# An eight-stage two-layer network on one core: one product moved from GpSimd to DVE, clears on ScalarE, loads one stage ahead

### What does this kernel compute?

```python
causal_kern = ALPHA * density[:, :, Sq - 1:] * window          # a table by distance, per head
scores = jnp.take(causal_kern, jnp.maximum(doff, 0), axis=-1)
scores = scores + qm[..., :, None] + km[..., None, :]
scores = scores + MIX * jnp.einsum('bhic,bhjc->bhij', qc, kc) / math.sqrt(CR)
scores = jnp.where(causal, scores, -1000000000.0)
attn = jax.nn.softmax(scores, axis=-1)
ctx = jnp.einsum('bhij,bhjd->bhid', attn, v)
return _ln(h + ffn, ln2_g, ln2_b)    # h = _ln(x + ctx @ out_w), ffn = gelu(h @ w1) @ w2
```

### What does the change do?

In every third bank of the first attention core DVE, not GpSimd, multiplies the third head. The rows of the score operands that must be zero are cleared by ScalarE, mostly inside the projection loop, instead of by DVE and ScalarE ahead of it. The table stage's constants and the mask are loaded during the projection; the constant rows of the operands are filled during the table stage. The first attention of layer 1 loads its first keys, queries and ceiling during its projection. Both output stages load the first two groups of sums and denominators at once and take reciprocals of these alone, with the rest following, and the loops of the layer-1 output are unrolled with the divisors one group ahead. Waits for weights move behind the first layer normalisation in both projections.

```diff
+    def by_vector(g):
+
+        return g % 3 == 1
+
+    def products(g):
+
+        late = sum(by_vector(i) for i in range(g))
+        return g * ADDED - late, late
+
...
-        mask = sb("mask", [P, 2 * P], BF16)
...
-            sp.dma_start(mask[:], D["later_key"]).then_inc(const_in, 16)
...
-                for j, heads in ((0, 2), (2, 1)):
+                for j, heads in ((0, 2),) if by_vector(g) else ((0, 2), (2, 1)):
...
-                pe.wait_ge(multiplied, (g + 1) * ADDED)
+                early, late = products(g + 1)
+                pe.wait_ge(multiplied, early)
+                if late:
+                    pe.wait_ge(multiplied_late, late)
                 pe.wait_ge(f_done, g + 1)
...
+            def multiply(g):
+
+                j = ADDED - 1
+                dve.wait_ge(e_done, (g + 1) * ADDED)
+                n = g // NB * STEPS + g % NB * QUAD + j
+                es, t = table_of(dve, n, e[:, (g * QUAD + j) % E_SLOTS, :])
+                nc.vector.tensor_tensor(es, es, t, ALU.mult).then_inc(multiplied_late, 1)
...
+                if n % QUAD == 0 and n and by_vector(n // QUAD - 1):
+                    multiply(n // QUAD - 1)
+            if by_vector(QUADS * NB - 1):
+                multiply(QUADS * NB - 1)
...
+TABLE_LOADS = 9
+
+
+def load_table_weights(sp, D, T):
+    for name, src in (("fp", "L0_attn_a_fp"), ("pos", "positions"), ("win", "window"), ("amps", "L0_attn_a_ampsT"), ("gmw", "L0_attn_a_gmw"),
+                      ("gmb", "L0_attn_a_gmb"), ("basis", "L0_attn_a_basis"), ("spread", "spread"), ("mask", "later_key")):
+        sp.dma_start(T[name][:], D[src]).then_inc(T["t_in"], 16)
...
-def clear_stack(nc, x, rows):
-
-    n = rows.shape[0]
-    zeros = x[P - n:P, 0:GROUP_BLOCKS, :].rearrange("p k d -> p (k d)")
+def clear_stack(nc, x, rows, first=0, n=STACKS * 4):
+
+    height = rows.shape[0]
+    zeros = x[P - height:P, 0:GROUP_BLOCKS, :].rearrange("p k d -> p (k d)")
     words = rows.rearrange("p s j t -> p (s j t)").bitcast(F32).rearrange("p (a t) -> p a t", t=GROUP)
-    return nc.scalar.activation(words, zeros.unsqueeze(1).broadcast_to([n, words.shape[1], GROUP]), ACT.Copy)
...
+            load_table_weights(sp, D, T)
             load_l0_ffn(sp, D, C)
-            sp.wait_ge(cleared, 1)
-            fill_stacks(sp, D, qs, ks, filled)
...
-            clear_stack(nc, x, ks[64:P]).then_inc(cleared, 1)
-            act.wait_ge(w_in, 16 * NW)
...
+                    for rows in ((qs[64:P],), (qs[32:64], ks[32:64]))[par]:
+                        clear_stack(nc, x, rows, b * STACKS, STACKS)
...
-            for dst, name in ((fp, "L0_attn_a_fp"), (pos, "positions"), (win, "window"), (amps, "L0_attn_a_ampsT"),
-                              (gmw, "L0_attn_a_gmw"), (gmb, "L0_attn_a_gmb"), (basis, "L0_attn_a_basis"), (spread, "spread")):
-                sp.dma_start(dst[:], D[name]).then_inc(w_in, 16)
+            sp.wait_ge(T["t_in"], 16 * TABLE_LOADS)
+            fill_stacks(sp, D, qs, ks, filled)
...
-            for dst, name in ((ow, "out_w"), (w1, "ffn_w1"), (b1, "ffn_b1"), (b2, "ffn_b2")):
+            def sums(g):
+                b, par = g // 2, g % 2
+                t = slice((1 - par) * GROUP, (2 - par) * GROUP)
+                sp.dma_start(dn[:, par, :], den[b * 16:(b + 1) * 16, t]).then_inc(cg_in[par], 16)
+                sp.dma_start(cg[:, par, :], cx[b * DIM:(b + 1) * DIM, t]).then_inc(cg_in[par], 16)
+
+            sums(0)
+            sums(1)
+            sp.dma_start(sel[:], D["spread"]).then_inc(p_in, 16)
+            sp.dma_start(ow[:], D["L0_attn_a_out_w"]).then_inc(p_in, 16)
+            sp.dma_start(ob[:], D["L0_attn_a_out_b"].broadcast_to([P, DIM])).then_inc(p_in, 16)
+            flat = den.rearrange("r (c t) -> (r c) t", t=GROUP)
+            sp.dma_start(dall[:], flat).then_inc(D_in, 16)
+            for dst, name in ((w1, "ffn_w1"), (b1, "ffn_b1"), (b2, "ffn_b2")):
                 sp.dma_start(dst[:], D[f"L0_attn_a_{name}"]).then_inc(w_in, 16)
             sp.dma_start(w2[:], D["L0_attn_a_ffn_w2"].rearrange("(t p) n -> p t n", p=P)).then_inc(w_in, 16)
-            sp.dma_start(sel[:], D["spread"]).then_inc(w_in, 16)
-            for dst, name in ((ob, "out_b"), (g1, "ln1_g"), (c1, "ln1_b"), (g2, "ln2_g"), (c2, "ln2_b")):
+            for dst, name in ((g1, "ln1_g"), (c1, "ln1_b"), (g2, "ln2_g"), (c2, "ln2_b")):
                 sp.dma_start(dst[:], D[f"L0_attn_a_{name}"].broadcast_to([P, DIM])).then_inc(w_in, 16)
-            flat = den.rearrange("r (c t) -> (r c) t", t=GROUP)
-            sp.dma_start(dall[:], flat).then_inc(D_in, 16)
-            sp.wait_ge(rd_done, 1)
+            for par in (0, 1):
+                sp.wait_ge(cg_in[par], 32)
+            sp.wait_ge(rd_done, 3)
             sp.dma_start(flat, dall[:]).then_inc(D_in, 16)
             sp.wait_ge(D_in, 32)
-            for g in range(GROUPS):
-                b, par = g // 2, g % 2
...
+            for par in (0, 1):
+                dve.wait_ge(cg_in[par], 32)
+                nc.vector.reciprocal(dn[:, par, :], dn[:, par, :]).then_inc(rd_done, 1)
+            take_sums(0)
             dve.wait_ge(D_in, 16)
             nc.vector.reciprocal(dall[:], dall[:]).then_inc(rd_done, 1)
+            dve.wait_ge(p_in, 48)
             dve.wait_ge(w_in, 16 * NW)
-            take_sums(0)
...
+            def ahead(sp, j):
+                if j == 0:
+                    sp.dma_start(ceiling[:], D["causal_ceiling"]).then_inc(ceiling_in, 16)
+                load_head(sp, qs, ks, dram, 0, 0, j, loaded0)
+
+            l1a_project(nc, D, x, C, f"{tag}p", v_all, dram, ahead)
+            attention_columns(nc, D, C, f"{tag}a", dram, v_all, cx, den, qs, ks, ceiling, loaded0, ceiling_in)
...
+                    if 3 <= g <= 6:
+                        for p in (0, 1):
+                            sp.wait_ge(sent[p], 16 * SENDS * 2)
+                        ahead(sp, g - 3)
...
-            load(0, 0)
...
+            def take_sums(g):
+
+                dve.wait_ge(cg_in[g % 2], (g // 2 + 1) * 32)
+                dve.wait_ge(c_done, g + 1)
+                if g >= 2:
+                    dve.wait_ge(y_done, g - 1)
+                nc.vector.tensor_tensor(cT[:, g % 2, :], cg[:, g % 2, :], pC[g % 2][:], ALU.mult).then_inc(c_in, 1)
+
+            def add(g):
+                xs = x[:, (g + 1) * GROUP_BLOCKS:(g + 2) * GROUP_BLOCKS, :]
+                dve.wait_ge(y_done, g + 1)
+                nc.vector.tensor_tensor(xs, xs, pY[g % 2][:].rearrange("p (k d) -> p k d", d=DIM), ALU.add).then_inc(x_done, 1)
+
+            for par in (0, 1):
+                dve.wait_ge(cg_in[par], 32)
+                nc.vector.reciprocal(dn[:, par, :], dn[:, par, :]).then_inc(rd_done, 1)
+            take_sums(0)
             dve.wait_ge(D_in, 16)
             nc.vector.reciprocal(dall[:], dall[:]).then_inc(rd_done, 1)
-            with dve.Fori(0, BATCH) as b:
-                for par in (0, 1):
-                    g = b * 2 + par
-                    dve.wait_ge(cg_in[par], (b + 1) * 32)
-                    dve.wait_ge(c_done, g + 1)
-                    nc.vector.tensor_tensor(cT[:, par, :], cg[:, par, :], pC[par][:], ALU.mult).then_inc(c_in, 1)
-                    xs = x[:, bass.ds((g + 1) * GROUP_BLOCKS, GROUP_BLOCKS), :]
-                    dve.wait_ge(y_done, g + 1)
...
-                    sp.wait_ge(loaded, 66)
-
-                @block.scalar
-                def _(act):
-                    act.wait_ge(padded, 1)
-                    clear_stack(nc, x, ks[32:64])
+                    sp.wait_ge(loaded, 67)
...
-                    nc.vector.memset(qs[32:64], 0.0)
-                    nc.vector.memset(qs[64:P], 0.0)
```

More of the change, by code:

```diff
@@ L1025, in load_stack, with attention_two_pass @@
         sp.dma_start(dst[lo:lo + 3, slot], singles[b, :, h0:h0 + 4, :]).then_inc(ready, 16)
-def attention_two_pass(nc, C, D, tag, qs, ks, qd, kd, qm, km, table, rows, v_all, cx, den):
+def attention_two_pass(nc, C, D, tag, qs, ks, qd, kd, qm, km, table, rows, v_all, cx, den, mask):
     HEADS, HD, QUAD, U = 64, 8, 4, SEQ // P
@@ L1095, in attention_two_pass @@
             ("hi_ready", "rest_ready", "mid_ready", "rows_ready", "rows_out"))
-        s2_done, e_done, multiplied, added, f_done, pv_done, o_out = (sem(n) for n in
-            ("s2_done", "e_done", "multiplied", "added", "f_done", "pv_done", "o_out"))
+        s2_done, e_done, multiplied, multiplied_late, added, f_done, pv_done, o_out = (sem(n) for n in
+            ("s2_done", "e_done", "multiplied", "multiplied_late", "added", "f_done", "pv_done", "o_out"))
         block = ctx.enter_context(nc.Block())
@@ L1422, in l0_attn_a @@
             qs, ks = (inner.enter_context(nc.sbuf_tensor(f"{tag}_{n}", [P, STACKS, 4, SEQ], BF16)) for n in ("qs", "ks"))
-            first(qs, ks)
-            l0a_project(nc, D, x, C, f"{tag}p", h0, v_all, pooled, qd, kd, qm, km, qs, ks)
-            l0a_table(nc, D, C, f"{tag}t", pooled, mods, table, qs, ks, qd, kd, qm, km)
```

(116 more changed lines are left out.)

83 lines of the change are left out of this document (31 added, 52 removed).

### What did one profiled run look like?

How to read it: one execution, slowest core, us unless ns; L and a number is a source line. 1 busy time by engine, 2 the same in 40 slices (tenths; PEclk the granted TensorE clock), 3 DMA queues, 4 the chain that set the end, 5 groups by cost and what they waited for, 6 DMA issues and landing times. The chain is left out here.

```text
span 3536.6 us, 67189 instructions
## 1 busy us (share of the span) xinstructions
PE 3063.8 (87%) x25048; PEld 1681.6 (48%) x25109; DVE 2372.6 (67%) x5082; ACT 1849.2 (52%) x3306; POOL 945.9 (27%) x655
## 2 busy tenths in 40 slices
PE   5678999975689999796599968999899999999899
PEld 2223444422367555573122226765455555555676
DVE  6468888855764554665599953224899999998222
ACT  4215666651255333363399934443566666666444
POOL 1008999990100332000000000000322232322100
PEclk9679999997888999897699978999899999999899
DMA  4212233311131000133422210005634334332000
GB/s 142 92 47 89 90 109 116 116 33 41 45 142 64 1 1 1 73 120 103 137 68 65 67 45 7 1 10 205 120 85 113 96 101 108 98 89 71 16 10 13
DMA packets 215136, 260.67 MB, mean 74 GB/s; under 512 B 45211, under 2 KB 165604, under 8 KB 212497
## 3 DMA queue, kind: packets, MB, share of 16 engines
q1 hardware_dynamic: 214849, 256.83, 24.3%
HBM read 200.72 MB, written 56.55 MB: 73 GB/s over the span
## 5 line engine op out<-in xcount | busy, mean ns | idle before, releaser
L1182 POOL TENSOR_TENSOR l0aa_e<-l0aa_e,l0aa_et 128x1024 f32<-128x1024 f32 (+1 forms) x288 | 512.1, 1829 | 46.7 <-ACT l0aa_e L1325 46.7
L2594 ACT ACTIVATE l1ba_sg<-l1ba_sg,l1ba_mn 128x128 f32<-128x128 f32 (+7 forms) x512 | 394.5, 775 | 187.5 <-DVE l1ba_mn L2646 186.5
L2646 DVE CUSTOM_DVE_ANT_0 l1ba_sg<-l1ba_pS,l1ba_tab 128x128 f32<-128x128 f32 (+7 forms) x512 | 368.7, 744 | 45.0 <-PE l1ba_pS L2535 29.1
L1353 DVE TENSOR_REDUCE l0aa_low<-l0aa_pP 128x8 f32<-128x1024 f32 x288 | 343.3, 1220 | 69.7 <-PE l0aa_pP L1206 65.7
L2656 DVE STREAM_TRANSPOSE l1ba_pT<-l1ba_sg 128x1024 f32<-128x1024 f32 (+3 forms) x344 | 367.2, 1068 | 18.9 <-ACT l1ba_sg L2594 13.3
L2556 PE MATMUL l1ba_pO<-l1ba_pT,l1ba_v 32*64 32x256 f32 x9216 | 322.7, 391 | 7.8 <-ACT l1ba_y L2609 7.8
L319 PEld LDWEIGHTS f_pY<-l_w,f_hT 128*128 128x128 f32 x2048 | 268.1, 192 | 123.6 <-issue 119.0
L3013 ACT ACTIVATE l1aa_e<-l1aa_e 128x1536 f32<-128x1536 f32 x192 | 284.4, 1483 | 42.8 <-DVE l1aa_e L3054 25.4
L2479 POOL TENSOR_TENSOR l1ba_co<-l1ba_co,l1ba_rb 128x1024 f32<-128x1024 f32 x64 | 151.6, 2368 | 554.0 <-ACT l1ba_co L2602 503.9
L282 ACT ACTIVATE f_hT<-f_pH,l_b 128x512 f32<-128x512 f32 x256 | 174.0, 687 | 237.3 <-PE f_pH L311 237.1
L1325 ACT ACTIVATE l0aa_e<-l0aa_pS 128x512 f32<-128x512 f32 x432 | 243.1, 593 | 87.9 <-PE l0aa_pS L1239 48.2
(11 more groups left out here) (406 smaller groups left out, 5104.2 us busy)
## 6 DMA issues: line engine op xcount, KB each, us to landing
f_wB<-l0f_weights SPq DMA_DIRECT2D x16, 2048.0 KB, 7.0
l1ba_rb<-l1b_rdd SPq DMA_DIRECT2D x64, 512.0 KB
l0aa_et<-l0a_table SPq DMA_DIRECT2D x16, 1536.0 KB, 7.5
l1b_qd<-l1bp_part SPq DMA_DIRECT2D x64, 256.0 KB, 2.3
l1ba_qs<-l1b_qd SPq DMA_DIRECT2D x48, 256.0 KB
l0aa_et<-l0a_table SPq DMA_DIRECT2D x16, 512.0 KB, 8.1
l1ba_tab<-l1b_table SPq DMA_DIRECT2D x32, 256.0 KB, 4.1
l1ba_qs<-l1b_qd SPq DMA_DIRECT2D x64, 128.0 KB
```

The lines of the kernel that those rows point to most:

```text
L1182: nc.gpsimd.tensor_tensor(es, es, t, ALU.mult).then_inc(multiplied, heads)
L1353: nc.vector.tensor_reduce(low1[:, t, :], pP[TURN[quad, t]][:].rearrange("p (u t) -> p u t", t=P), AX.X, ALU.min).then_inc(p1_low, 1)
L2594: nc.scalar.activation(row, row, ACT.Exp, bias=mn[:, r % 2, i + k:i + k + 1], scale=-1.0, accum_out=den[:, r % 2, i + k:i + k + 1]).then_i ...
L2646: nc.vector.tensor_tensor_reduce(row, scores, bias, 1.0, 3e38, ALU.add, ALU.min, mn[:, r % 2, h:h + 1]).then_inc(m_done, 1)
```

### How long did it take before?

| | before |
|---|---|
| median of 3 runs | 3537.21 us (3518.18 to 3543.86) |
| the profiled execution | 3538.38 us, span 3536.6 us |
| TensorE (PE) busy | 3063.8 us, 87% |
| VectorE (DVE) busy | 2372.6 us, 67% |
| ScalarE (ACT) busy | 1849.2 us, 52% |
| GpSimd (POOL) busy | 945.9 us, 27% |
| mean granted TensorE clock | 0.924 |

### Faster or slower?

Run time went down by 1.2%.

| | before | after |
|---|---|---|
| median of 4 runs each | 3533.57 us (3518.18 to 3543.86) | 3490.04 us (3484.51 to 3494.57) |
| ratio | | 0.988, 95% interval 0.9839 to 0.992 |
| span of the profiled execution | 3536.6 us | 3482.7 us |
| DVE busy | 2372.6 us | 2405.4 us |
| GpSimd busy | 945.9 us | 909.2 us |

The kernel became 43.5 us faster. That is a sum of two large opposite parts. The first table divides the two traces at the first or last start of an instruction on the path (the views by tile list these).

The account below looks back on a forecast made before the run. It took GpSimd to bound the first attention core, then DVE at no less than 3.36 us a bank. Gains of 20 (core) + 40 (stage starts) + 5 (program start), 65 us, turn 3537 into 3470 us, between 3430 and 3505.

Parts of the forecast that it names:

- GpSimd sets the pace: First attention core: GpSimd, busy 100.00 of 100 us, limits the pace; the change saves it 0.4 us a bank.
- DVE has an eighth of its time free; the pace falls to 3.36 us a bank.: First attention core: DVE, 88% busy, absorbs the product; pace drops from 3.56 us a bank, 20 us taken as won.
- The product at 680 ns, the time of DVE's add: First attention core: DVE's added 128x512 product costs 680 ns in every third bank, 0.23 us more a bank.
- The starts give 45 us: Exposed stage starts return about 40 us of TensorE's 98 us of waits; shortened clears and memsets at program start some 5.
- a third to a half: Five stage starts: this share of TensorE's 98 us of waits comes back, about 40 us; draining the stage before stays.
- The clears in the projection loop cost nothing: Projection loop: the clears moved there fall in ScalarE's waits for TensorE and should add no time.
- The strongest way to the other side: First attention core: product delays DVE's reductions, contends for SBUF; 3.8 us a bank, 35 us lost, 3555 us; no separate chance.

### Why was the prediction right in its range and wrong in its parts?

The time, 3490 us, lay within 3430 to 3505, and the change was faster as forecast. The gain was 43.5 us, forecast 65. Two of its terms were wrong, in opposite directions: the first attention core was to become 20 us shorter and became 25.2 us longer, and the starts of the stages were to give 45 us and gave 62.8. That the sum still fell into the range is luck; the account behind it was wrong where it matters.

**The main cause.** The loads one stage ahead, the shorter start and the clears gave 62.8 us: with DVE's product put back on GpSimd and all the rest of the change kept, the kernel took 3464.0 us against 3526.8 before. DVE's product took 26 of these back: with it, the first attention core lasts 549.3 us, without it 523.4, and the kernels 3490.0 and 3464.0. The 62.8 and the 43.5 us were measured in two sessions, in which the kernel before took 3526.8 and 3533.6 us, so they do not differ by just 26.

**"GpSimd sets the pace", because it is busy for 100 of 100 us.** This step failed. The core repeats a quad, four heads in nine banks, and a quad took 32.0 us. With the third head's product left out altogether, GpSimd was busy 88.67 us of 100, and a quad still took 32.0. What set the pace was DVE's stream of instructions with its waits for TensorE: before the change DVE was idle for 3.8 us of a quad, and it stayed at 3.8 us in every run that added an operation at the product's place. GpSimd's own limit seems to lie close below (whether it would hold 32.0 us by itself was not tried): the last quad, in which DVE is busy for only 5.5 us, took 30.8 us with all products on GpSimd and 28.2 without the third head's. Its relief paid only at the ends of the core, 15.6 us in all, and some of that is one wait of TensorE for DVE, 5.50 us, that was gone without the product. A busy share of 100% says that an engine has no time left; it does not say that the others wait for it. The waits pointed to this already: from 350 to 750 us before the change, DVE waited 43.6 us for TensorE's first-pass banks (the banks that DVE's reductions empty), TensorE's weight loads waited 37.5 us for these reductions, and they waited only 6.4 us for GpSimd (total, times, longest):

```profile
DVE l0aa_low L1353 <- PE l0aa_pP L1206: 43.6, 96, 1.1
PEld l0aa_pP L1199 <- DVE l0aa_low L1353: 37.5, 60, 0.8
...
PEld l0aa_pO L1253 <- POOL l0aa_e L1182: 6.4, 26, 1.1
```

**"DVE has an eighth of its time free; the pace falls to 3.36 us a bank."** This step failed too, and it is the costly one: in the steady part, thirteen quads, the core lost 35.8 us, and only because its ends became 10.7 us shorter is the loss 25.2. DVE's idle time was not slack. DVE and TensorE hand two first-pass banks and three score banks to and fro, each waiting in turn, and every us put into DVE's stream at that place lengthened the loop by nearly as much: operations of 488, 675 and 954 ns made a quad longer by 0.39, 0.58 and 0.86 us for each, in quads with a granted clock of 1.00. Taking time out of that stream works likewise: with reductions over half the columns, and no product, a quad fell to 29.9 us.

**The product at 680 ns, the time of DVE's add.** Mis-sized: it took 954 ns. The add has one operand in PSUM, the product has both in SBUF, while GpSimd reads there. A maximum over the same columns, with one SBUF operand, took 675 ns at the same place and left GpSimd's one-head instruction at 1282 ns, which beside the product rose to 1509. By this comparison, in which the output differs too, 0.58 of the 0.86 us that a product costs is plain time of DVE, and the rest, 0.28, goes with the contention. The trace of before had a sign of it: DVE's one operation with two SBUF operands, of 32x128 only, took 280 to 9647 ns there, 744 in the median.

**"The starts give 45 us."** The direction was right, the size too small; it measured 62.8. The start of the program alone gave 15.4 us instead of 5, as the first normalised block came at 9.7 us instead of 25.1. The trace of before shows two memsets of DVE ahead of that block, 5.2 us each, which the change removes:

```profile
L3163 DVE MEMSET l0a_qs<- 32x6144 uint32 x1 | 5.2, 5178 | 1.3 <-issue 1.3
L3164 DVE MEMSET l0a_qs<- 64x6144 uint32 x1 | 5.2, 5178 | 1.3 <-issue 1.3
```

How much the moved wait for weights adds to that was not tried. TensorE's waits at the starts of five stages fell from 98.1 to 60.1 us, 38.0 against the 40 that were taken, so that the guess of a third to a half held; two new waits of 5.0 and 5.1 us stand against it. The table stage ran 10.5 us shorter, which was not forecast: its clock rose sooner, as the last section shows.

**"The clears in the projection loop cost nothing."** Held: from its first normalised block to its last part the projection took 84.8 us, before 87.0, and TensorE waited 20.4 us for ScalarE in it both times.

**The strongest way to the other side** was that the product delays DVE's reductions and contends with GpSimd, so that a bank takes 3.8 us and 35 us are lost. It had the mechanism right: a bank took 34.76 / 9 = 3.86 us, and the thirteen steady quads lost 35.8 us. The end was still faster, since the core's ends regained 10.7 us and the starts gave more than that way allowed.

### What carries over to other kernels?

An engine that is busy all the time in a balanced ring is not thereby the one that sets the pace; before work is moved off it, leave that work out once and see whether the period moves. Before work is moved onto an engine with idle time, ask what its idle time waits for: if it waits for the engine that waits for it, the added time can be paid almost in full, here 0.8 to 0.9 of it. Price an operation by a row with the same operands in the same memories, not only the same shape, and where two parts of a change can be separated, time them apart: here one part hid the loss of the other.

### What did the runs show of the hardware?

DVE's operation with two SBUF operands depends on where it meets GpSimd: the same 128x512 product took 680 ns at best, 954 on average after the reduction and 1958 ahead of it. The add, with one operand in PSUM, kept 677 to 680 ns in all these runs. The longest case is in the kernel before: an operation of 32x128 only took 9.65 us inside a run of eight GpSimd products without a gap. The same operation took 0.75 us inside an equally unbroken run at another place, and why it lasted so long here was not tried:

```profile
737.23 14.22 POOL L1182 TENSOR_TENSOR l0aa_e<-l0aa_e,l0aa_et 128x512 f32<-128x512 f32 x8
...
741.95 9.65 DVE L1380 TENSOR_TENSOR l0aa_mp<-l0aa_rest,l0aa_mp 32x128 bf16<-32x128 f32 x1
```

The table stage became shorter without a change to its arithmetic. The windows of 20 us from about its first work of TensorE (the eighth number is the granted clock), before:

```profile
126.00:146.00 20.00, 9.35 (x14) 3.04 (x13) 9.51 (x27) 2.41 (x5) 0.00 (x0) 0.50 0.12 38
146.00:166.00 20.00, 20.00 (x23) 5.36 (x23) 6.80 (x6) 3.90 (x4) 0.00 (x0) 0.50 0.26 89
166.00:186.00 20.00, 20.00 (x34) 5.45 (x32) 9.28 (x9) 4.22 (x4) 0.00 (x0) 0.77 0.00 0
```

and after:

```profile
103.00:123.00 20.00, 9.39 (x14) 3.17 (x13) 9.50 (x27) 2.62 (x5) 0.51 (x3) 0.50 0.18 52
123.00:143.00 20.00, 20.00 (x36) 5.67 (x34) 9.80 (x8) 5.60 (x6) 0.00 (x0) 0.81 0.25 86
143.00:163.00 20.00, 20.00 (x43) 5.97 (x43) 13.00 (x11) 5.48 (x6) 0.00 (x0) 1.00 0.00 0
```

In both the clock begins at 0.50, the level of 1.2 GHz, and TensorE is busy 9.4 us of the first window and all of the second; after the change the second window already runs at 0.81 on average, before it still at 0.50. Ahead of that stretch TensorE had stood idle 14.3 us before and 8.7 us after the change. The run with the product back on GpSimd shows the same early rise (its stage's products of frequencies and weights, first to last, took 56.2 us in both, 66.6 before). What made the clock rise sooner was not tried.
